# High-place one-hot rows of chunks 0 to 2: from ScalarE's own compare to TensorE's distances

## The chip, the cores and the metric

The kernel runs on all 8 cores of one Trainium2 chip, each core on its own part of the input and without any exchange. A core has five engines that run side by side, each through its own list of instructions in order: TensorE (PE in the profile; PEld is its weight load), VectorE (DVE), ScalarE (ACT), GpSimd (POOL) and SyncE (SP, which issues the DMAs). They wait for one another on semaphores. Matrix products land in PSUM, which has eight banks of 512 float32 columns; all else lies in SBUF. The metric is the device time of one execution on the slowest core, in microseconds.

## The reference

An RWKV-like layer and a layer of product-key experts share the normalised input; the result is `x + s * silu(f)`.

```python
def step(S, inp):                                   # the recurrence, token by token
    r_, w_, k_, v_, kk_, b_ = inp
    sab = jnp.einsum('bhvk,bhk->bhv', S, kk_)
    S = S * jnp.exp(w_)[:, :, None, :] + sab[..., None] * b_[:, :, None, :] + v_[..., None] * k_[:, :, None, :]
    y = jnp.einsum('bhvk,bhk->bhv', S, r_)
    return (S, y)
...
s1 = jnp.einsum('bshd,nd->bshn', q1, K1)            # the experts: 64 x 64 keys, 8 heads, 10 of them each
s2 = jnp.einsum('bshd,nd->bshn', q2, K2)
v1, i1 = jax.lax.top_k(s1, TOPK)
v2, i2 = jax.lax.top_k(s2, TOPK)
...
h = jnp.einsum('bsd,bshkd->bshk', x, w_down)
h = jax.nn.gelu(h, approximate=False) * scores
out = jnp.einsum('bshk,bshkd->bsd', h, w_up)
```

The input is 4 sequences of 2048 tokens and 256 channels.

## The kernel before

**The scan.** A core's tokens are cut into segments that are scanned together: 16 rounds of 16 steps, 256 steps in all. A step is a short cycle over three engines. DVE makes `t_kk` from the state (L1650), PE multiplies it into `ps_u` (two matmuls of 128x384), DVE multiplies `ps_u` by `behind` (L1656), and DVE adds `t_dvk` to get the next state in `ring` (L1667). POOL makes `t_dvk` from the same state meanwhile (L775, L781).

**The work beside it.** All else is put between these by hand, at numbered steps. Two rounds make a tile of 32 steps, counted 0 to 31 here. A tile's queries pick 80 experts for each of 128 tokens in the tile before (steps 0 to 27), and the experts' products follow in the tile after. Projections of the next round (`a_transpose`, `a_mix`, `a_delta`, `a_round1` to `a_round3` and so on) stand at steps 0 to 15 and again at 16 to 31; they run PE, ACT, PE, DVE in turn. So 8 tiles are scanned, numbered 0 to 7 below; a stretch ahead of the first one (the rounds' loop with `r < 0`) prepares round 0, picks the experts of the first 128 tokens and has no scan.

**The one-hot rows.** Which experts a token takes comes as 80 numbers of 12 bits, held with the 80 choices as partitions and the 128 tokens as columns. The low 5 bits and the softmax weights give small one-hot rows on DVE; the high 7 bits give rows of 128 places for each token. The 128 tokens go in 8 chunks of 16; a chunk's high rows, `oh_a`, are 80 x 2048 in float16, in one of four buffers. `weights` (PE, at steps 1, 6, 15, 16, 17, 19, 22 and 24) multiplies a chunk's rows with the small ones into `ps_s[k % 2]`, and `weigh` (DVE) takes the result. The high rows are made in three ways:

- Chunks 0 to 2 on ACT (`high_quarter`): a quarter of a chunk is four tokens. For each, `Abs` of the row of places minus the token's number, with the number as bias from `neg_hi` (L882, 80 x 128); then one `Relu` of 1 minus that over the quarter (L887, 80 x 512). Twelve quarters, at the steps of `HIGH_AT`: -3, -2, -2, -1, -1, 0, 0, 1, 2, 2, 3, 4, where -3 is step 29 of the tile before.
- Chunks 3 to 6 through PE (`distances`): two float16 matmuls of 512 columns put the distances of four tokens into a PSUM bank, `ps_a0` or `ps_h`. ACT takes their `Abs` into `oh_a` (`one_hots_from_distances`, L904), and after four of those one `Relu` over the whole chunk (L908). The sixteen quarters stand at the steps of `DISTANCES_AT`, with place 0 right behind the scan's matmuls of the step and place 1 at the end of PE's work in it. PE does not start a quarter before ACT has taken the one before (`s_taken`).
- Chunk 7 on DVE by a compare (L1375).

**What sets the order.** Each engine's list is written step by step; nothing is moved by a scheduler. A wait on PE holds all that stands behind it in PE's list, the scan's next `ps_u` among it.

Of the kernel before, what the change touches and what calls it, by code (L numbers as in the profile page):

```python
# [161 lines left out]
def build(nc, x, params, end_params, down, up, iota_e, vscratch, kept, kept_v, kept_g, out, rounds):  # L162
    tiles = rounds // 2
    with ExitStack() as ctx:
# [659 lines left out]
        def _(act):  # L824
# [47 lines left out]
            def high_quarter(u, quarter):  # L872

                k, part = HIGH_ON_ACT[quarter // 4], quarter % 4
                if quarter == 0:
                    act.wait_ge(s_selc, u + 1)
                if part == 0:
                    need(act, s_s, NCH * u + k - HIGH_BUFFERS + 1)  # L880
                for m in range(4 * part, 4 * part + 4):
                    i = sc.activation(v(oh_a[k % HIGH_BUFFERS], m * P, (1, P), n=SEL),  # L882
                                      v(iota_e16, 0, (2, P), n=SEL), ACT.Abs, bias=v(neg_hi, k * CH + m, (1, 1), n=SEL))
                i.then_inc(s_far, 1)
                act.wait_ge(s_far, len(HIGH_AT) * u + quarter + 1)
                o = v(oh_a[k % HIGH_BUFFERS], 4 * part * P, (1, 4 * P), n=SEL)
                sc.activation(o, o, ACT.Relu, bias=1.0, scale=-1.0).then_inc(s_high, 1)  # L887

            def high_at(turn, jt):

                return [(u, q) for u, gone in ((turn.t - 1, 0), (turn.t, 1)) if u in range(tiles)
                        for q, at in enumerate(HIGH_AT) if at == jt - JT * gone]

# [1290 lines left out]
```

## Time and profile before

| | |
|---|---|
| time, median of 3 runs | 1258.35 us (1256.92 to 1258.64) |
| the profiled execution's own time | 1257.66 us |
| its span on the slowest core, 6 | 1255.9 us |
| spans of the cores | 1250.4 to 1255.9 us |
| mean granted TensorE clock, cores | 0.935 to 0.940 |
| first and last `t_kk` of the scan on core 6 | 81.6 and 1178.0 us |

The span is what the profile covers, from the first instruction to the last. Each step takes 3.0 to 5.4 us in tiles 1 to 6, and a tile 137 to 139 us. The times repeat from tile to tile almost to the tenth of a microsecond, so one tile can stand for six. PE's busy time counts modelled ends of pipelined matmuls; where a stream of 16 matmuls that are each 0.27 us long takes 1.9 us, they start 0.11 us apart.

### The profile page before, as it was taken

How to read it: one execution, taken by the hardware profiler on the slowest of the kernel's cores; microseconds unless marked ns; L12 is line 12 of the kernel's file. 1: busy time of each engine (PE TensorE's matmuls, PEld its weight loads, DVE VectorE, ACT ScalarE, POOL GpSimd, SP SyncE). 2: the span in 40 equal slices, each digit the busy share in tenths (PEclk: the TensorE clock that was granted, in tenths of full speed). 3: DMA queues.
4: the chain of work that ended last, by engine and by line, in shares of the span. 5: the costliest groups of instructions: out<-in, count | busy, mean ns of one | idle time of the engine just before them, and what ended most of it. 6: DMA issues, size and time to landing. Idle time of an engine off the chain costs nothing.

```text
span 1255.9 us, 24494 instructions; the slowest of 8 cores (1250.4 to 1255.9 us)
## 1 busy us (share of the span) xinstructions
PE 1089.5 (87%) x8358; PEld 880.7 (70%) x8358; DVE 1069.6 (85%) x3548; ACT 658.3 (52%) x1512; POOL 863.5 (69%) x1160
## 2 busy tenths in 40 slices
PE   3567999889999999989989999989988998998973
PEld 2445777777777777867777777867777786876852
DVE  3878889989999889999998989998998998577348
ACT  1365554765466555565376555565466546652022
POOL 0035778777887779777877788687876888769400
PEclk9656899999999999999999999999899999999977
DMA  9310001010110102010101001010101010011340
GB/s 300 107 33 7 29 20 45 25 41 20 33 37 10 44 10 53 17 41 20 45 25 33 29 10 52 8 41 21 41 24 41 20 33 24 17 36 25 122 138 33
DMA packets 80989, 53.65 MB, mean 43 GB/s; under 512 B 51808, under 2 KB 77536, under 8 KB 80224
## 3 DMA queue, kind: packets, MB, share of 16 engines
...
## 4 chain that ended last, share of the span: by engine, by line
PE 40%; DVE 33%; ACT 11%; POOL 7%; issue 7%; DMA 1%; DVEq 0%; SPq 0%; POOLq 0%; ACTq 0%
PE ps_a L1690 11%; PE ps_f L1690 10%; PE ps_h L1690 9%; PE ps_u L1690 7%; DVE ring L1667 4%; DVE t_kk L1650 3%; PE ps_s L1690 3%; DVE ps_u L1656 2%; DVE scores L1295 2%; POOL t_dvk L775 2%; POOL zr L750 2%; DVE scores L1300 2%; DVE sel L1304 1%; DVE topi L1252 1%; POOL t_dvk L781 1%
## 5 line engine op out<-in xcount | busy, mean ns | idle before, releaser
L775 POOL TENSOR_TENSOR t_dvk<-ring,decay 128x384 f32<-128x384 f32 x256 | 232.0, 906 | 190.8 <-DVE ring L1667 190.4
L1690 PE MATMUL ps_u<-t_kk,cst 128*128 128x384 f32 x512 | 230.8, 534 | 54.6 <-DVE t_kk L1650 54.1
L1690 PEld LDWEIGHTS ps_f<-zr,cst 128*128 128x128 f32 x2048 | 244.5, 194 | 16.4 <-issue 2.1
L1690 PE MATMUL ps_f<-zr,cst 128*128 128x96 f32 x2048 | 247.9, 277 | 1.2 <-DVE zr L1424 1.2
L1656 DVE TENSOR_TENSOR ps_u<-ps_u,behind 128x384 f32<-128x384 f32 x256 | 142.3, 556 | 97.1 <-PE ps_u L1690 96.6
L750 POOL TENSOR_TENSOR zr<-ring,r_t 128x256 f32<-128x256 f32 x252 | 193.0, 781 | 0.0
L781 POOL TENSOR_TENSOR t_dvk<-t_dvk,vk 128x128 f32<-128x128 f32 x256 | 161.8, 632 | 24.8 <-POOL t_dvk L775 0.9
L1690 PEld LDWEIGHTS ps_h<-xh,wdown 128*128 128x128 f32 x1024 | 129.8, 203 | 38.0 <-ACT gh L1039 33.1
L1690 PE MATMUL ps_h<-xh,wdown 128*128 128x128 f32 x1024 | 136.4, 290 | 21.7 <-ACT gh L1039 21.4
L1690 PEld LDWEIGHTS ps_u<-t_kk,cst 128*128 128x128 f32 x512 | 85.4, 197 | 92.0 <-DVE t_kk L1650 81.5
L1650 DVE TENSOR_TENSOR t_kk<-ring,ps_k 128x384 f32<-128x384 f32 x256 | 139.7, 546 | 3.8
L1667 DVE TENSOR_TENSOR ring<-ps_u,t_dvk 128x384 f32<-128x384 f32 x256 | 139.4, 545 | 3.9 <-POOL t_dvk L781 1.0
L1690 PE MATMUL ps_h<-wup,gh 128*128 128x256 f32 x512 | 128.4, 399 | 5.2 <-DVE gh L1393 5.2
L882 ACT ACTIVATE oh_a<-iota_e,neg_hi 80x128 f16<-80x128 f16 x384 | 121.6, 388 | 0.0
L1690 PEld LDWEIGHTS ps_h<-wup,gh 128*128 128x128 f32 x512 | 100.8, 201 | 29.4 <-DVE gh L1393 10.9
L743 POOL TENSOR_TENSOR zr<-ring,k_fin 128x64 f32<-128x64 f32 (+1 forms) x192 | 116.6, 623 | 0.0
L729 POOL TENSOR_TENSOR vk<-vk,k_fin 128x256 f32<-128x256 f32 x128 | 93.3, 744 | 1.1 <-DVE k_fin L1196 1.1
L1039 ACT ACTIVATE gh<-ps_h 128x512 f32<-128x512 f32 x64 | 38.2, 598 | 91.1 <-PE ps_h L1690 90.8
L1690 PE MATMUL ps_a<-xf,cst 128*128 128x64 f32 (+2 forms) x576 | 73.2, 283 | 7.8 <-DVE xf L1157 6.2
L1690 PEld LDWEIGHTS ps_s<-oh,oh_a 80*128 80x128 f16 x2048 | 66.3, 97 | 18.2 <-issue 8.5
L1690 PEld LDWEIGHTS ps_a<-xf,cst 128*128 128x128 f32 (+1 forms) x576 | 69.9, 196 | 12.7 <-DVE xf L1157 9.2
L1690 PE MATMUL ps_s<-oh,oh_a 80*128 80x32 f16 (+1 forms) x2048 | 66.7, 184 | 0.0
...
## 6 DMA issues: line engine op xcount, KB each, us to landing
vk<-v_scratch SPq DMA_DIRECT2D x128, 128.0 KB
...
```

What stands on the lines that cost most here:

```text
L729: gp.tensor_tensor(o, o, v(k_fin[n % 2], m * TOK + q * QT + SS, (0, N), (1, SS)), ALU.mult).then_inc(s_vk, 1)
L743: i = gp.tensor_tensor(v(zr, base + 2 * ZK + i0, (STEPS, FIRST), (OT, N), (1, count)), states(STEPS * q + i0 - 1, m * HW + 2 * OWN * N, FI ...
L750: i = gp.tensor_tensor(v(zr, base + (kind - 1) * ZK, (STEPS, OWN), (OT, N), (1, STEPS)), states(STEPS * q, m * HW + (kind - 1) * OWN * N, ...
L775: gp.tensor_tensor(v(t_dvk, 0, *STATE), state_after(j - 1), of_step(decay[turn.par], j), ALU.mult).then_inc(s_pd, 1)
L781: gp.tensor_tensor(o, o, v(vk, j // STEPS * VQ + j % STEPS, (N * SS, HALVES), (STEPS, OWN), (SS, N)), ALU.add).then_inc(s_dvk, 1)
L882: i = sc.activation(v(oh_a[k % HIGH_BUFFERS], m * P, (1, P), n=SEL), v(iota_e16, 0, (2, P), n=SEL), ACT.Abs, bias=v(neg_hi, k * CH + m, (1 ...
L1039: sc.activation(v(gh, q * 512, (1, 512)), ps_h[:, :], ACT.Gelu).then_inc(s_gelu, 1)
L1295: cb.inc(ve.tensor_tensor(grid, v(posf, 16 * h, (16, 2), (1, TOPK), (0, NCAND)), c_("iota_c", 0, (0, 2), (0, TOPK), (1, NCAND)), ALU.is_eq ...
L1650: ve.tensor_tensor(v(t_kk, 0, *STATE), state_after(j - 1), of_step(before, j), ALU.mult).then_inc(s_tkk, 1)
L1656: ve.tensor_tensor(v(ps_u, 0, *STATE), v(ps_u, 0, *STATE), of_step(behind[par], j), ALU.mult).then_inc(s_ub, 1)
L1667: ve.tensor_tensor(state_after(j), v(ps_u, 0, *STATE), v(t_dvk, 0, *STATE), ALU.add).then_inc(s_state, 1)
L1690: return te.matmul(o, lhs, rhs, start=first, stop=last)
```

## The change

The ACT quarters of chunks 0 to 2 go, and with them `high_quarter`, `neg_hi`, its copy (L1014) and two semaphores. `FAR_CHUNKS` and `DISTANCES_AT` gain chunks 0 to 2: twelve more quarters of two matmuls each on PE, and on ACT twelve `Abs` of 80 x 512 from PSUM and three `Relu` of 80 x 2048 a tile. Their bank is `ps_s[1]`. The steps are (-4, 1), (-3, 1), (-2, 1), (-1, 0) for chunk 0, (0, 1), (1, 0), (1, 1), (2, 0) for chunk 1 and (2, 1), (3, 0), (3, 1), (4, 1) for chunk 2, the second number being the place.

```diff
-HIGH_ON_ACT = (0, 1, 2)
-HIGH_AT = (-3, -2, -2, -1, -1, 0, 0, 1, 2, 2, 3, 4)
-FAR_CHUNKS = (3, 4, 5, 6)
-DISTANCES_AT = ((10, 1), (12, 0), (12, 1), (13, 1), (14, 0), (14, 1), (15, 0), (15, 1),
+FAR_CHUNKS = (0, 1, 2, 3, 4, 5, 6)
+DISTANCES_AT = ((-4, 1), (-3, 1), (-2, 1), (-1, 0), (0, 1), (1, 0), (1, 1), (2, 0), (2, 1), (3, 0), (3, 1), (4, 1),
+                (10, 1), (12, 0), (12, 1), (13, 1), (14, 0), (14, 1), (15, 0), (15, 1),
...
-            return ps_a0 if k < 5 else ps_h
+            return ps_s[1] if k < 3 else ps_a0 if k < 5 else ps_h
...
-                            sc.activation(neg_hi[:, :], v(ps_s[0], 0, (1, P), n=SEL), ACT.Copy, scale=-1.0)
...
-                        for u, q in high_at(turn, jt):
-                            high_quarter(u, q)
-                        for q in distances_at(turn, jt, 1):
-                            one_hots_from_distances(t - 1, q)
+                        for place in (0, 1) if r < 0 else (1,):
+                            for u, q in distances_at(turn, jt, place):
+                                one_hots_from_distances(u, q)
...
                 if quarter == 0:
                     pe.wait_ge(s_sel, u + 1)
+                    need(pe, s_g, NCH * u)
+                if k == 3 and part == 0:
                     pe.wait_ge(s_c3, 2 * u + 2)
...
-                if by_act:
-                    pe.wait_ge(s_high, len(HIGH_AT) * u + 4 * (HIGH_ON_ACT.index(k) + 1))
+                if k == 1:
+                    pe.wait_ge(s_taken, len(DISTANCES_AT) * u + 3 * PARTS)
```

Three places show how the lists change. PE at steps 28 to 30 of a tile, before. `ps_u<-t_kk` is the scan's matmul of a step, the row of `ss` is `a_norm_by_head`, `low_k` is `a_norm_over_channels`, `pairs` the key scores and `wup` the experts' second product:

```order
L1787 MATMUL ps_a<-cst,ss 16x128
L1690 MATMUL ps_u<-t_kk,cst 128x384
L1690 MATMUL ps_a<-low_k,cst 128x128 x2
L1690 MATMUL ps_a<-cst,pairs 128x256 x2
L1690 MATMUL ps_h<-wup,gh 128x256 x2
L1690 MATMUL ps_u<-t_kk,cst 128x384
```

The same stretch of PE in the change, where `ident,hif` and `iota_e,less_one` are the two matmuls of a distance:

```order
L1760 MATMUL ps_a<-cst,ss 16x128
L1663 MATMUL ps_s<-ident,hif 80x512
L1663 MATMUL ps_s<-iota_e,less_one 80x512
L1663 MATMUL ps_u<-t_kk,cst 128x384
L1663 MATMUL ps_a<-low_k,cst 128x128 x2
L1663 MATMUL ps_a<-cst,pairs 128x256 x2
L1663 MATMUL ps_h<-wup,gh 128x256 x2
L1663 MATMUL ps_s<-ident,hif 80x512
L1663 MATMUL ps_s<-iota_e,less_one 80x512
L1663 MATMUL ps_u<-t_kk,cst 128x384
```

A distance now stands ahead of the scan's matmul in both steps. PE at steps 3 and 4, before (`zr` is the read-out of the states, `wdown` the experts' first product, `xf` is `a_round1`):

```order
L1690 MATMUL ps_u<-t_kk,cst 128x384
L1690 MATMUL ps_f<-zr,cst 128x3x32 x8
L1690 MATMUL ps_h<-xh,wdown 128x128 x8
L1690 MATMUL ps_u<-t_kk,cst 128x384
L1690 MATMUL ps_a<-xf,cst 128x64 x4
```

And in the change:

```order
L1663 MATMUL ps_u<-t_kk,cst 128x384
L1663 MATMUL ps_s<-ident,hif 80x512
L1663 MATMUL ps_s<-iota_e,less_one 80x512
L1663 MATMUL ps_f<-zr,cst 128x3x32 x8
L1663 MATMUL ps_h<-xh,wdown 128x128 x8
L1663 MATMUL ps_s<-ident,hif 80x512
L1663 MATMUL ps_s<-iota_e,less_one 80x512
L1663 MATMUL ps_u<-t_kk,cst 128x384
L1663 MATMUL ps_a<-xf,cst 128x64 x4
```

Step 3 has two distances, one on each side of the read-out and the product. ACT at steps 28 to 30, before (`pairs` are the queries, `low_k` is what `a_norm_over_channels` waits for):

```order
L862 ACTIVATE pairs<-ps_a,cst 128x128 x4
L999 COPY low_k<-ps_a 16x128
L1013 CAST hi_t<-ps_s 80x128
L1014 ACTIVATE neg_hi<-ps_s 80x128
L1015 CAST lo_t<-ps_s 80x128
L1016 ACTIVATE w_t<-ps_s 80x128
L870 COPY scores<-ps_a 128x512
L882 ACTIVATE oh_a<-iota_e,neg_hi 80x128 x4
L887 ACTIVATE oh_a<-oh_a 80x512
L870 COPY scores<-ps_a 128x512
```

And in the change:

```order
L859 ACTIVATE pairs<-ps_a,cst 128x128 x4
L879 ACTIVATE oh_a<-ps_s 80x512
L975 COPY low_k<-ps_a 16x128
L988 CAST hi_t<-ps_s 80x128
L989 CAST lo_t<-ps_s 80x128
L990 ACTIVATE w_t<-ps_s 80x128
L867 COPY scores<-ps_a 128x512
L879 ACTIVATE oh_a<-ps_s 80x512
L867 COPY scores<-ps_a 128x512
```

The first `Abs` of a distance stands ahead of the copy to `low_k`.

## Rows read from the trace of the kernel before

**Rows 1.** Page: busy time by engine, and the chain's shares by engine.

```profile
PE 1089.5 (87%) x8358; PEld 880.7 (70%) x8358; DVE 1069.6 (85%) x3548; ACT 658.3 (52%) x1512; POOL 863.5 (69%) x1160
...
PE 40%; DVE 33%; ACT 11%; POOL 7%; issue 7%; DMA 1%; DVEq 0%; SPq 0%; POOLq 0%; ACTq 0%
```

**Rows 2.** Chain of waits, tile 4, steps 3 to 9: start us, us, what.

```profile
654.09 0.46 DVE t_kk L1650
654.60 0.91 PE ps_u L1690 x2
...
659.73 3.26 PE ps_a L1690 x28
...
673.22 0.37 ACT xf L959
...
685.85 0.38 PE ps_h L1690
```

**Rows 3.** Timeline, PE, scan's matmuls, steps 29 to 4 (start, us, [idle before]).

```profile
628.79 0.91 PE L1690 MATMUL ps_u<-t_kk,cst 128*128 128x384 f32 x2
...
636.31 0.91 PE L1690 MATMUL ps_u<-t_kk,cst 128*128 128x384 f32 x2 [0.16 <-DVE t_kk L1650]
...
641.11 0.91 PE L1690 MATMUL ps_u<-t_kk,cst 128*128 128x384 f32 x2 [0.86 <-DVE t_kk L1650]
...
645.07 0.91 PE L1690 MATMUL ps_u<-t_kk,cst 128*128 128x384 f32 x2 [0.41 <-DVE t_kk L1650]
...
649.62 0.91 PE L1690 MATMUL ps_u<-t_kk,cst 128*128 128x384 f32 x2 [0.45 <-DVE t_kk L1650]
...
654.60 0.91 PE L1690 MATMUL ps_u<-t_kk,cst 128*128 128x384 f32 x2 [1.33 <-DVE t_kk L1650]
...
658.92 0.81 PE L1690 MATMUL ps_u<-t_kk,cst 128*128 128x384 f32 x2
```

**Rows 4.** Timeline, PE: a distance of chunk 3 and the scan's matmul behind it.

```profile
692.18 0.39 PE L1690 MATMUL ps_a<-ident,hif 128*80 128x512 f16 x1
...
692.64 0.81 PE L1690 MATMUL ps_u<-t_kk,cst 128*128 128x384 f32 x2
```

**Rows 5.** Timeline, PE: the next distance behind a scan's matmul, tile 0.

```profile
153.33 0.81 PE L1690 MATMUL ps_u<-t_kk,cst 128*128 128x384 f32 x2
154.22 0.41 PE L1690 MATMUL ps_a<-ident,hif 128*80 128x512 f16 x1
```

**Rows 6.** Timeline, DVE: where step 3 uses PE's result.

```profile
656.21 0.56 DVE L1656 TENSOR_TENSOR ps_u<-ps_u,behind 128x384 f32<-128x384 f32 x1
```

**Rows 7.** ACT: page's group of removed `Abs`; tile view's group of a distance's `Abs`.

```profile
L882 ACT ACTIVATE oh_a<-iota_e,neg_hi 80x128 f16<-80x128 f16 x384 | 121.6, 388 | 0.0
...
L904 ACT ACTIVATE oh_a<-ps_a x64: 574/593/595, 139.8 to 1126.6; 80x512 f16<-80x512 f32 x64
```

**Rows 8.** Timeline, ACT, step 29: the copy that `a_norm_over_channels` waits for.

```profile
629.02 0.24 ACT L999 COPY low_k<-ps_a 16x128 f32<-16x128 f32 x1
```

**Rows 9.** Timeline, DVE, ahead of the scan and in tile 0.

```profile
80.77 0.29 DVE L1207 TENSOR_TENSOR bv<-v_t,ps_a 128x128 f32<-128x128 f32 x1 [1.65 <-PE ps_a L1690]
...
88.54 0.42 DVE L1131 TENSOR_TENSOR xx<-ps_a,xnt 128x256 f32<-128x256 f32 x1 [2.40 <-ACT xnt L920]
```

**Rows 10.** Windows (length; busy PE, PEld, DVE, ACT, POOL; clock; DMA): steps 3-4, 10.

```profile
515.53:525.53 10.00, 9.41 (x62) 8.71 (x63) 8.64 (x41) 4.09 (x9) 6.20 (x9) 0.83 0.01 2
654.01:662.60 8.59, 8.00 (x62) 7.22 (x63) 8.55 (x41) 4.33 (x10) 6.21 (x9) 1.00 0.02 4
548.91:553.61 4.70, 4.66 (x37) 4.05 (x37) 3.23 (x7) 0.90 (x2) 3.74 (x6) 1.00 0.41 127
685.93:691.32 5.39, 5.39 (x30) 4.74 (x31) 2.79 (x6) 0.90 (x2) 3.73 (x6) 0.68 0.35 113
```

**Rows 11.** Timeline, PE, scan's matmuls of steps 0 and 1 of tile 7.

```profile
1055.68 0.91 PE L1690 MATMUL ps_u<-t_kk,cst 128*128 128x384 f32 x2 [0.84 <-DVE t_kk L1650]
...
1059.07 0.84 PE L1690 MATMUL ps_u<-t_kk,cst 128*128 128x384 f32 x2
```

More of the change, by code:

```diff
@@ L430, in build @@
         s_oh = sem("s_oh")
-        s_far = sem("s_far")
-        s_high = sem("s_high")
         s_dist = sem("s_dist")
@@ L545, in distances_at @@
         def distances_at(turn, jt, place):
-            return [q for q, at in enumerate(DISTANCES_AT) if turn.experts and at == (jt, place)]
+            return [(u, q) for u, gone in ((turn.t - 1, 0), (turn.t, 1)) if u in range(tiles)
+                    for q, at in enumerate(DISTANCES_AT) if at == (jt - JT * gone, place)]
         def distance_bank(k):
-            return ps_a0 if k < 5 else ps_h
+            return ps_s[1] if k < 3 else ps_a0 if k < 5 else ps_h
         def turns():
@@ L870, in scores_in @@
                 sc.copy(v(scores, 512 * half, (1, 512)), tile_bank(u)[:, :]).then_inc(s_scores, 1)
[L872 to L892, printed above, removed]
             def one_hots_from_distances(u, quarter):
@@ L912, in _ @@
                 for j in range(J):
-                    for q in distances_at(turn, turn.jt + j, 0):
-                        one_hots_from_distances(t - 1, q)
+                    if r >= 0:
+                        for u, q in distances_at(turn, turn.jt + j, 0):
+                            one_hots_from_distances(u, q)
                     if turn.silu and turn.jt + j == 0:
@@ L1039, in _ @@
                             sc.activation(v(gh, q * 512, (1, 512)), ps_h[:, :], ACT.Gelu).then_inc(s_gelu, 1)
-                        for u, q in high_at(turn, jt):
-                            high_quarter(u, q)
-                        for q in distances_at(turn, jt, 1):
-                            one_hots_from_distances(t - 1, q)
+                        for place in (0, 1) if r < 0 else (1,):
+                            for u, q in distances_at(turn, jt, place):
+                                one_hots_from_distances(u, q)
             for s in range(FIRST):
@@ L1373, in one_hots @@
                 cc.inc(ve.tensor_tensor(all_places(oh_e, ER), places(ER), over_places(lo_t, k, ER), ALU.is_equal))
-                if k not in HIGH_ON_ACT + FAR_CHUNKS:
+                if k not in FAR_CHUNKS:
                     ve.tensor_tensor(all_places(oh_a[k % HIGH_BUFFERS], P), places(P), over_places(hi_t, k, P), ALU.is_equal)
@@ L1880, in weights @@
                     o = v(ps_s[k % 2], m * ER, (1, ER))
-                    if k in HIGH_ON_ACT + FAR_CHUNKS:
+                    if k in FAR_CHUNKS:
                         lhs = v(oh_a[k % HIGH_BUFFERS], m * P, (1, P), n=SEL)
@@ L2010, in _ @@
                         mm(v(ps_u, 0, (1, SW)), c_("headones", 0, (1, P)), t_kk[:, :]).then_inc(s_u, 1)
-                    for q in distances_at(turn, turn.jt + j, 0):
-                        distances(t - 1, q)
+                    if r >= 0:
+                        for u, q in distances_at(turn, turn.jt + j, 0):
+                            distances(u, q)
                     if turn.project and j == 0:
                         if turn.experts and turn.jt:
-                            pe.wait_ge(s_taken, len(DISTANCES_AT) * (t - 1) + 2 * PARTS)
+                            pe.wait_ge(s_taken, len(DISTANCES_AT) * (t - 1) + 5 * PARTS)
                         a_transpose(n)
@@ L2057, in _ @@
                             picks(t)
+                        if r < 0:
+                            for place in (0, 1):
+                                for u, q in distances_at(turn, jt, place):
+                                    distances(u, q)
                     if turn.project and j == 10:
@@ L2063, in _ @@
                         a_bonus(n)
-                    for q in distances_at(turn, turn.jt + j, 1):
-                        distances(t - 1, q)
+                    if r >= 0:
+                        for u, q in distances_at(turn, turn.jt + j, 1):
+                            distances(u, q)
             products_by_token()
```

3 lines of the change are left out of this document (removed).

## The prediction

> **What bounds the kernel now.** I read the page first: PE is busy 87% and DVE 85% of the span, ACT 52%, and the chain that ended last lies on PE for 40%, DVE 33%, ACT 11% [rows 1]. So no engine is the bound throughout; what matters is who holds the chain in the stretch that the change touches, steps 28 to 4. The chain of waits tells it for tile 4. Up to step 3 PE waits for the others. With `t_kk` of step 3 it goes over to PE: the scan's matmul at 654.60, and from there PE without a gap through read-out, `wdown`, `a_round1` at 659.73 and on to `a_round2` of step 6; then ACT from 673.22 to the gelu, and PE again at 685.85 [rows 2]. Whatever delays PE in steps 3 to 6 delays all that follows, and nothing later gives it back, since ACT and PE only hand each other the same lateness.
>
> The second view is PE's timeline at each scan matmul: the bracket is the time that PE sat idle before it, waiting for `t_kk` [rows 3]. There is none at step 29, 0.16 at 31, 0.86 at 0, 0.41 at 1, 0.45 at 2, 1.33 at 3, none at 4. This is the cover under which added PE work can hide. It is a little larger than the bracket: a pair that waits is 0.91 long and a queued one 0.81 [rows 3], 0.10; and the matmuls ahead are shown with modelled ends some 0.16 past the moment at which a next one could start. I take 0.2 at step 29, 0.42 at 31, 1.1 at 0, 0.67 at 1, 0.71 at 2, 1.59 at 3 and nothing at 30 and 4.
>
> **What ACT gives.** The removed `Abs` were 121.6 us of ACT's time in 384 instructions [rows 7]; 96 of a distance's kind at 0.593 [rows 7] are 57, so ACT gets lighter. That is worth something only where the chain waits for ACT in these steps. In tiles 1 to 7 it doesn't: the chain enters ACT only at 673.22, behind PE [rows 2]. Tile 0 is the exception: there DVE waits 2.40 us for `xnt` [rows 9], a copy that stands behind quarters in ACT's list. That wait goes.
>
> **What a distance costs PE.** From the first matmul of one to the scan matmul behind it is 0.46 us (692.18 to 692.64) [rows 4]; that is 0.23 for each of the two. Twelve a tile are 5.5 us of PE.
>
> The Trainium skill ("TensorE: Matmul & The Clock Gate", section "Back-to-back issue gap") states that 512-column matmuls in a sustained stream come 0.131 us apart. By it a distance would take 0.26 and, in the working below, a tile would lose about 1.0 us where I get 2.1. The row differs, 0.23 apart, and I go by the row.
>
> **What a distance costs by its waits.** All distances of the three chunks share one bank, so PE must wait until ACT has taken the one before. With one at the end of a step and the next right behind the scan matmul, as at (0, 1) and (1, 0), only that matmul lies between. The trace has it: the scan matmul starts at 153.33, takes 0.65 to 0.7 of PE when queued, and the distance starts at 154.22: about 0.2 lost [rows 5]. I put 0.2 at steps 31, 1, 2 and 3. The lower bound is nothing, if ACT is prompt and PE late anyhow; the upper is about 0.6, where an `Abs` of 0.593 [rows 7] has still to begin behind other ACT work, such as a chunk's `Relu`.
> At step 28 the first `Abs` is put ahead of ACT's copy for `a_norm_over_channels` [rows 8]. It must itself wait for the distance on PE, and the copy goes from 629.02 to about 629.9, so PE, which is then 0.26 late, becomes some 0.7 late there.
>
> **The sum for a tile of 1 to 6.** I follow how late PE stands at each scan matmul, adding 0.46 a distance and the waits, and taking off the cover. Step 29: 0.46 - 0.2 = 0.26. Step 30: 0.7 + 0.46 = 1.16. Step 31: 1.16 + 0.46 - 0.42 = 1.20. Step 0: 1.20 + 0.2 + 0.46 - 1.1 = 0.76. Step 1: 0.76 + 0.46 - 0.67 = 0.55. Step 2: 0.55 + 0.2 + 0.92 - 0.71 = 0.96. Step 3: 0.96 + 0.2 + 0.92 - 1.59 = 0.49. Up to here it may stay hidden, because DVE comes to the result later than PE has it: at step 3, 656.21 [rows 6] against 654.60 + 0.91 = 655.51 [rows 3], 0.70. From step 3 on PE is the chain: step 4: 0.49 + 0.2 + 0.92 = 1.61, step 5: + 0.46 = 2.07. So a tile loses 2.1 us; without any wait for ACT the same line gives 0.26, 0.72, 0.76, 0.12, 0, 0.21, 0, 0.92, 1.38. Six tiles: 12.4 us (8.3 without the waits).
>
> **Tile 7** has no top-10 work on DVE, and PE waits for `t_kk` only at step 0 (0.84) and not at step 1 [rows 11]; I take steps 2 to 4 there as step 1. With PE the chain from step 0, its eight distances and the lateness carried in cost in full: 0.76 + 8 x 0.46 + 3 x 0.2 = 5.0 (3.7 at the least).
>
> **Tile 0 and the stretch ahead of it.** Four distances now stand in PE's list ahead of `a_bonus`, for whose result DVE already waits 1.65 us before the scan can begin [rows 9]; each waits for ACT in turn. I estimate 2.6 us later for the first `t_kk`, of which most comes back when DVE no longer waits 2.40 for `xnt`; then eight distances at the lower clock of that stretch, mostly under PE's long idle times. I take +1.5, between -2.4 (the relief alone) and +4 (no relief).
>
> **The clock.** In tile 3 the granted clock falls to its lower level for a while in steps 3 and 4, after PE's idle times of steps 0 to 3; tile 5 does the same. These steps take 10.00 us at a mean of 0.83 in tile 3, and 8.59 at 1.00 in tile 4: 1.41 each [rows 10]. With those idle times filled I expect both falls to go: -2.8 us.
>
> Together 12.4 + 5.0 + 1.5 - 2.8 = 16.1 us on the profiled execution's 1257.66: 1273.8, which I call 1274. The median of the runs shown stands 0.7 above that execution, well inside the range.
>
> **The rivals.**
> - *The waits for ACT cost nothing*, only PE's own time does: 8.3 + 3.7 + 0 - 2.8 = 9.2, so 1267. For it: cover at steps 0 to 3 is generous. Against: the wait stands in the trace in the very same arrangement [rows 5]. 0.14.
> - *More falls of the clock go.* Step 10 has them too: 5.39 us at 0.68 in tile 4 against 4.70 at 1.00 in tile 3 [rows 10], 0.7 in each of three tiles; and tile 0 might reach the upper level sooner, its 1.5 gone. That gives 1270. Against: at step 9 PE idles while it waits for ACT's gelu, which the change leaves. 0.08. The Trainium skill ("TensorE: Matmul & The Clock Gate", section "Why this matters for your kernels") speaks for this one, as it asks for PE without idle gaps so that its rate holds.
> - *The waits grow*: a distance's `Abs` finds ACT in a 1.9 us `Relu` or a gelu, and PE stands still with the scan matmul behind it, 1 us more a tile: 1282. 0.06.
> - *No change*: the two long matmuls run in the shadow of weight loads (PEld is busy 7.22 of 8.59 us in steps 3 and 4 [rows 10], so the streams there are paced by them): 1258. Against: the next scan matmul starts only 0.46 after [rows 4]. 0.04.
> - *Faster*: ACT's quarters, not PE, set the pace of steps 28 to 4. Then tile 0 gives 2.4 and the clock 2.8: 1252.5. It decides if PE comes to step 3's matmul on time and the three distances of steps 3 and 4 find cover; the chain through PE [rows 2] shows none. 0.06.
>
> My forecast has 0.62. Slower than before by over 0.2%, some 2.5 us and about what a measurement of this kernel can tell from no change, is the sum of the first three and the forecast: 0.90; within it 0.04; faster 0.06. The range leaves out the last two cases and the far end of the growing waits: 1261 to 1283.
>
> **What would show it.** In the changed profile: steps 3 and 4 of tiles 1 to 6 longer by 1.3 to 1.6 us, step 5 by 0.4 or so, the others by little; DVE's wait for PE in front of L1656 grows there and not in steps 28 to 2; PE's brackets at steps 31 to 3 shrink to little or nothing; step 4 of tiles 3 and 5 no longer apart from the other tiles. Tile 7 is longer by about 5 us in steps 0 to 4. The first `t_kk` comes about 2.6 us later, and no wait for `xnt` follows it. I am wrong if steps 3 to 5 keep their length, if the distances stand less than 0.4 us in PE's way, or if the chain in steps 28 to 4 turns out to have been ACT's.

## The result and the profile after

The changed kernel takes 1269.24 us (median of 4 runs), against 1258.47 for the kernel before on the same chip: a ratio of 1.0085, with a 95% interval of 1.0068 to 1.0102. It is slower, as forecast, and inside the range of 1261 to 1283, but by 10.8 us and not by 16. One of the four runs (1283.33 us) fell in a slower state, in which the cores of one die show a lower clock: it counts in the median, not in the ratio or in means over cores. Both mechanisms on which the forecast rests, TensorE's time and its waits, are there; the term for tile 0 has the wrong sign, and the clock term missed one place.

The page of the changed kernel (its slowest core, 7), in the order of [rows 1] with the granted clock's slices:

```profile
span 1266.1 us, 24531 instructions; the slowest of 8 cores (1262.6 to 1266.1 us)
...
PE 1115.6 (88%) x8550; PEld 893.5 (71%) x8550; DVE 1067.9 (84%) x3548; ACT 586.1 (46%) x1144; POOL 863.5 (68%) x1160
...
PEclk9779999999999999989999999989999999999976
...
PE 56%; DVE 23%; ACT 11%; issue 6%; POOL 3%; DMA 1%; DVEq 0%; SPq 0%; ACTq 0%; POOLq 0%
```

ACT is 72 us lighter and the time is longer: what its relief bought (some 2 us in tile 0, below) is small against what was lost. PE's share of the chain has gone from 40% to 56%.

**Where the time went.** Taking the starts of `t_kk` in both traces as marks, I compared all eight cores stretch by stretch. Medians over the cores of after less before, in us. The first row counts from ScalarE's first `decay` (at 63.1 us in the trace of the kernel before); what lies ahead of it, and behind the last `t_kk`, is in the row of start and end:

| stretch | measured | predicted |
|---|---|---|
| up to the first `t_kk` | +2.3 | +2.6 |
| tile 0 | -8.0 | -1.1 (with the row above: +1.5) |
| tiles 1 to 6 | +11.3 | +12.4 - 2.8 = +9.6 |
| tile 7 | +4.4 | +5.0 |
| start and end | +0.4 | 0 |
| all | +10.4 | +16.1 |

The same stretches as windows on the slowest core of each kernel. Columns: stretch, length, busy time of PE, PEld, DVE, ACT, POOL, granted clock, DMA share, GB/s. First the kernel before: tile 0, tiles 1 to 6, tile 7.

```profile
81.62:227.22 145.60, 129.47 (x899) 99.61 (x899) 127.65 (x435) 84.93 (x198) 103.37 (x138) 0.83 0.10 27
227.22:1055.09 827.87, 762.13 (x6136) 620.72 (x6136) 767.39 (x2601) 482.02 (x1113) 652.08 (x870) 0.98 0.11 30
1055.09:1177.99 122.90, 113.35 (x938) 93.38 (x939) 78.05 (x154) 54.02 (x111) 95.37 (x135) 0.97 0.18 50
```

Then the changed kernel: the same three, and to answer [rows 10], steps 3 and 4 of tiles 3 and 4 and step 10 of tiles 3 and 4.

```profile
84.48:222.09 137.61, 122.76 (x918) 95.23 (x919) 126.90 (x435) 71.20 (x137) 103.47 (x138) 0.94 0.10 29
222.09:1060.53 838.44, 788.39 (x6287) 634.81 (x6285) 766.04 (x2601) 427.65 (x834) 651.83 (x870) 0.98 0.11 29
1060.53:1187.80 127.27, 117.65 (x955) 95.49 (x955) 78.25 (x154) 50.00 (x86) 95.47 (x135) 0.97 0.18 49
514.33:524.38 10.05, 9.89 (x78) 8.44 (x77) 8.75 (x41) 4.20 (x6) 6.20 (x9) 1.00 0.01 2
655.33:665.29 9.96, 9.85 (x76) 8.45 (x77) 8.66 (x41) 4.11 (x6) 6.20 (x9) 1.00 0.01 3
548.21:554.84 6.63, 6.63 (x30) 5.97 (x31) 2.80 (x7) 0.90 (x2) 3.73 (x6) 0.55 0.29 90
689.12:693.81 4.69, 4.65 (x37) 4.04 (x37) 3.23 (x6) 0.90 (x2) 3.73 (x6) 1.00 0.39 123
```

Three things are to be read here. Tile 0 has become 8 us shorter, with added PE work in it: its clock went from 0.83 to 0.94. Steps 3 and 4 of tile 4 went from 8.59 us to 9.96, both at a clock of 1.00: this is added PE work that shows in full. The same steps of tile 3 went from 10.00 at 0.83 to 10.05 at 1.00: the same work is paid for there by the clock that no longer falls. And step 10 of tile 3, 4.70 at 1.00 before [rows 10], is now 6.63 at 0.55: a fall has come in at another place. (In tile 4 it is the other way about: 5.39 before, 4.69 now. Over all cores the falls at step 10 have become more, below.)

The chain of waits of the changed kernel through steps 3 to 5 of tile 4 (start, us, what), which answers [rows 2]:

```profile
656.04 0.58 PE ps_s L1663 x2
...
656.71 0.60 ACT oh_a L879
...
657.35 0.64 PE ps_s L1663 x2
657.99 1.76 PE ps_f L1663 x16
659.75 1.81 PE ps_h L1663 x16
661.56 0.44 PE ps_s L1663 x2
662.00 0.65 PE ps_u L1663 x2
662.65 3.09 PE ps_a L1663 x28
```

The two new kinds of cost stand in it: a distance, that of place (3, 1), in PE's own line ahead of the scan's matmul of step 4 (661.56, 0.44), and at 656.71 an `Abs` of ACT between two distances that share the bank. The scan's matmuls on PE at steps 0 and 3 have lost their brackets of [rows 3] (0.86 and 1.33), and that of step 4 has none as before:

```profile
643.09 0.81 PE L1663 MATMUL ps_u<-t_kk,cst 128*128 128x384 f32 x2
...
656.45 0.81 PE L1663 MATMUL ps_u<-t_kk,cst 128*128 128x384 f32 x2
...
661.84 0.81 PE L1663 MATMUL ps_u<-t_kk,cst 128*128 128x384 f32 x2
```

and DVE, which found PE's result ready in step 4 before, waits for it now (timeline of DVE, step 4 of tile 4, before and after):

```profile
660.01 0.54 DVE L1656 TENSOR_TENSOR ps_u<-ps_u,behind 128x384 f32<-128x384 f32 x1
```
```profile
662.68 0.57 DVE L1629 TENSOR_TENSOR ps_u<-ps_u,behind 128x384 f32<-128x384 f32 x1 [1.27 <-PE ps_u L1663]
```

The stretch ahead of the scan, PE's timeline. Two of the four distances of chunk 0 wait visibly for ACT to take the one before (1.17 and 0.71), and the product that the `bv` of [rows 9] needs comes behind the last of them, at 83.21:

```profile
80.07 0.41 PE L1663 MATMUL ps_s<-ident,hif 128*80 128x512 f16 x1 [1.17 <-ACT oh_a L879]
...
82.73 0.41 PE L1663 MATMUL ps_s<-ident,hif 128*80 128x512 f16 x1 [0.71 <-ACT oh_a L879]
...
83.21 0.38 PE L1663 MATMUL ps_a<-xxx,cst 128*128 128x128 f32 x2
```

### The profile page after: what moved, and what is told of

Same layout as the page of the kernel before. It is cut to its first block, busy times and chain, and to the rows that moved or that the text cites. A ratio compares the mean times of both kernels' runs of the same rounds, so it can differ in the third digit from the quotient of the medians.

```text
span 1266.1 us, 24531 instructions; the slowest of 8 cores (1262.6 to 1266.1 us)
## 1 busy us (share of the span) xinstructions
PE 1115.6 (88%) x8550; PEld 893.5 (71%) x8550; DVE 1067.9 (84%) x3548; ACT 586.1 (46%) x1144; POOL 863.5 (68%) x1160
## 4 chain that ended last, share of the span: by engine, by line
PE 56%; DVE 23%; ACT 11%; issue 6%; POOL 3%; DMA 1%; DVEq 0%; SPq 0%; ACTq 0%; POOLq 0%
PE ps_h L1663 15%; PE ps_a L1663 13%; PE ps_f L1663 13%; PE ps_u L1663 8%; PE ps_s L1663 6%; DVE ring L1640 2%; DVE t_kk L1623 2%; DVE scores L1268 2%; ACT oh_a L879 2%; DVE ps_u L1629 1%; DVE scores L1273 1%; DVE sel L1277 1%; ACT oh_a L883 1%; DMA gh<-in_iota 1%; POOL t_dvk L772 1%
## 5 line engine op out<-in xcount | busy, mean ns | idle before, releaser
L1663 PEld LDWEIGHTS ps_f<-zr,cst 128*128 128x128 f32 x2048 | 241.5, 192 | 14.4 <-issue 1.6
L1663 PE MATMUL ps_u<-t_kk,cst 128*128 128x384 f32 x512 | 219.7, 511 | 33.7 <-DVE t_kk L1623 33.0
L1663 PE MATMUL ps_f<-zr,cst 128*128 128x96 f32 x2048 | 245.0, 275 | 1.2 <-DVE zr L1397 1.2
L1663 PEld LDWEIGHTS ps_u<-t_kk,cst 128*128 128x128 f32 x512 | 88.0, 193 | 71.2 <-DVE t_kk L1623 53.7
L1663 PEld LDWEIGHTS ps_h<-wup,gh 128*128 128x128 f32 x512 | 101.2, 202 | 29.6 <-DVE gh L1366 11.3
L883 ACT ACTIVATE oh_a<-oh_a 80x2048 f16<-80x2048 f16 x56 | 107.0, 1911 | 1.8
L879 ACT ACTIVATE oh_a<-ps_s 80x512 f16<-80x512 f32 x96 | 56.8, 591 | 81.2 <-PE ps_s L1663 81.1
```

The costliest lines, as they stand in the source:

```text
L879: sc.activation(v(rows, part * 512, (1, 512), n=SEL), v(distance_bank(k), 0, (1, 512), n=SEL), ACT.Abs).then_inc(s_taken, 1)
L883: sc.activation(rows[:, :], rows[:, :], ACT.Relu, bias=1.0, scale=-1.0).then_inc(s_near, 1)
L1663: return te.matmul(o, lhs, rhs, start=first, stop=last)
```

## Experiments

Theories after the comparison. *Clock*: tile 0 got shorter because the added products keep TensorE's clock up there. *Relief*: it got shorter because ACT has less to do. For tiles 1 to 6: *PE time* (the distances stand in PE's way at steps 3 and 4) against *waits* (PE stands still until ACT has emptied the bank). All the experiments were compared with runs of the kernel before on the same chip; the three sets ran on three chips. In the table, "mean core" is the mean span of all eight cores, "slowest" that of the slowest core; for the kernel before these are 1253.5 and 1256.5 in the first set of runs (e1 to e4), 1252.7 and 1256.4 in the second (e5 to e9), 1252.6 and 1255.4 in the third.

| kernel | median us | ratio, 95% interval | mean core | slowest |
|---|---|---|---|---|
| changed | 1269.24 | 1.0085 (1.0068 to 1.0102) | 1264.5 | 1267.0 |
| e1_pe_only | 1271.17 | 1.0098 (1.0083 to 1.0113) | 1265.0 | 1269.0 |
| e2_fill0 | 1257.38 | 0.9986 (0.9977 to 0.9995) | 1250.5 | 1254.9 |
| e3_dist0 | 1257.33 | 0.9986 (0.9977 to 0.9996) | 1249.8 | 1254.5 |
| e4_act_relief | 1258.20 | 0.9994 (0.9977 to 1.0012) | 1252.2 | 1256.9 |
| e5_two | 1258.59 | 1.0004 (0.9993 to 1.0014) | 1252.7 | 1256.3 |
| e7_warm | 1244.38 | 0.9892 (0.9877 to 0.9907) | 1240.1 | 1242.5 |
| e8_warm0 | 1244.52 | 0.9892 (0.9876 to 0.9909) | 1240.6 | 1242.5 |
| e9_after_warm | 1258.96 | 1.0003 (0.9992 to 1.0014) | 1254.8 | 1256.7 |
| e10_pe_warm | 1254.68 | 0.9980 (0.9971 to 0.9989) | 1251.1 | 1253.3 |
| e11_best | 1240.56 | 0.9870 (0.9855 to 0.9884) | 1236.6 | 1238.7 |
| e12_seven | 1243.95 | 0.9896 (0.9881 to 0.9911) | 1239.5 | 1242.2 |

For these the tables of the order were rewritten so that each tile can have its own way of making chunks 0 to 2: `FAR_OF` gives the chunks that come by distances, `ACT_OF` those from ScalarE's quarters, `FILL_OF` the places of pairs of products that nobody reads. With the same way in all tiles they give the order of the kernel before or of the changed one.

**Tile 0: clock or relief.** Three kernels: PE's pairs without ACT's relief (e2), both, in tile 0 alone (e3), and ACT's relief without PE's pairs (e4), which leaves the high rows of chunks 0 to 2 out, so that their part of the gathered output is missing.

```diff
 e2_fill0:
+FAR_OF = lambda u: ()
+ACT_OF = lambda u: (0, 1, 2)
+FILL_OF = lambda u: ((-4,1),(-3,1),(-2,1),(-1,0),(0,1),(1,0),(1,1),(2,0),(2,1),(3,0),(3,1),(4,1)) if u == 0 else ()
+            def fill(u, q):
+                mm(v(ps_s[1], 0, (1, 512), n=SEL), hif16[:, :], v(ident16, 4 * q, (1, 4), (0, P)), True, False)
+                mm(v(ps_s[1], 0, (1, 512), n=SEL), less_one16[:, :], v(iota_e16, 0, (0, 4), (2, P)), False, True)
 e3_dist0:
+FAR_OF = lambda u: (0, 1, 2) if u == 0 else ()
+ACT_OF = lambda u: () if u == 0 else (0, 1, 2)
 e4_act_relief:
+FAR_OF = lambda u: ()
+ACT_OF = lambda u: ()
+            for i in range(3):
+                ve.memset(oh_a[i][:, :], 0.0)
```

> ScalarE's quarters stay for every tile, and TensorE's twelve pairs of products are added for tile 0 alone, read by nobody. Theory clock: tile 0 loses 5 to 6 us and the stretch ahead of it gains 1 to 2, so 1253 to 1255, with the low-clock time between 75 and 215 us falling from 46 to about 20. Theory relief: tile 0 keeps its length, the clock what it was, 1258 to 1260.

> Chunks 0 to 2 come by distances for tile 0 alone, and from ScalarE's quarters for tiles 1 to 7. If the time of the changed kernel is a sum over tiles, this takes its part of the stretch ahead (+2.3) and of tile 0 (-8.0) and none of the rest: 1258.4 - 5.7 = 1252.7, in 1251.5 to 1254.5. If the gain of tile 0 needs the later tiles' way as well (its last steps already hold products and rows for tile 1), 1254 to 1257.

> The rows of chunks 0 to 2 are not made at all (zeros are written once at the start, so that part of the gathered output is left out): ScalarE has neither quarters nor distances' rows, TensorE nothing new. Theory clock: tile 0 loses only what step 1 waited for the copy of xnt, 2.0 to 3.0 us; the low-clock time stays above 35 us; the other tiles within 0.3 each; 1254.5 to 1257. Theory relief: tile 0 loses 7 to 8, 1248 to 1251. For tiles 1 to 6, theory waits also says that ScalarE's quarters cost nothing there before: no change.

Relief falls as the main cause. With ACT freed and PE as before (e4), tile 0 loses the 2.0 us of step 1, little else that is steady (2.5 to 3.5 in all on cores 4 to 7), and the clock stays where it was: windows of 75 to 215 us on core 5, first the kernel before, then the changed kernel, then e4.

```profile
75.00:215.00 140.00, 121.99 (x873) 94.98 (x873) 122.41 (x429) 80.45 (x185) 96.74 (x129) 0.83 0.10 27
```
```profile
75.00:215.00 140.00, 120.51 (x920) 92.40 (x919) 128.33 (x437) 72.84 (x140) 101.54 (x135) 0.96 0.10 27
```
```profile
75.00:215.00 140.00, 122.44 (x874) 95.22 (x875) 122.89 (x429) 59.02 (x126) 96.98 (x128) 0.83 0.10 27
```

Over the eight cores the same window has 0.80 to 0.84 before, 0.93 to 0.96 after, and no more than 0.86 in e4. With PE's pairs and an ACT as busy as ever (e2) it has 0.86 to 0.96, and tile 0 is 5.1 us shorter (median of the cores). So the clock theory holds. But all three expected times were missed: e2 took 1257.4 and not 1253 to 1255, e3 1257.3 and not 1252.7, and e4 1258.2 and not 1254.5 to 1257. The largest piece of the gain is one step, 7, which takes 7.6 to 8.1 us on all eight cores before and 4.3 on those where the clock doesn't fall in it. It doesn't fall on 6 of 8 cores in the changed kernel's profile, on 5 in that of e2, on 3 in that of e3, although e3 has the changed kernel's order up to step 27. e2's slowest core, 4, is one where it does (step 7 of tile 0 lies here at the lower level of 1.2 GHz from end to end):

```profile
115.70:123.26 7.56, 4.81 (x13) 2.56 (x11) 4.39 (x25) 4.24 (x11) 0.88 (x2) 0.50 0.04 4
```

The mean core of e2 and e3 has gained 3.0 and 3.6 us, the slowest one, which is the time, 1.6 and 2.0. In e4 they have gained 1.3 and lost 0.4. A gain that comes to some of the cores is worth little in a program that ends with its slowest core.

**Tiles 1 to 6: PE's time or the waits.** e1 has PE's pairs in every tile, without the waits for ACT, and ACT's quarters as before. e5 leaves chunk 2 to ACT.

```diff
 e1_pe_only:
+ACT_OF = lambda u: (0, 1, 2)
+FILL_OF = lambda u: ((-4,1),(-3,1),(-2,1),(-1,0),(0,1),(1,0),(1,1),(2,0),(2,1),(3,0),(3,1),(4,1))
 e5_two:
+FAR_OF = lambda u: (0, 1)
+ACT_OF = lambda u: (2,)
+QUARTERS_AT = {0: (-3, -2, -2, -1), 1: (-1, 0, 0, 1), 2: (2, 2, 3, 4)}
```

> This kernel keeps ScalarE's twelve quarters and their waits as in the kernel before, and only adds TensorE's twelve pairs of distance products per tile, at the places that the change gives them, into a bank that nobody reads. Theory PE time (the loss in tiles 1 to 6 is TensorE's own time at steps 2 to 4, no matter who writes the rows): step 4 of tiles 1 to 6 gains 1.3 us where it had no clock fall, tiles 1 to 6 together 8 to 11, tile 7 3 to 4.5. Theory waits (the loss is matmuls waiting for ScalarE's Abs and Relu): tiles 1 to 6 gain under 3 in all. On tile 0, theory clock (the added columns keep TensorE's clock up in the stretch where it was low): tile 0 loses 5 to 6, all of it outside step 1, the low-clock time falls from 46 to about 20 us. Theory relief (tile 0's 8 us come from ScalarE having less to do): tile 0 stays within 1 us. By clock and PE time the whole comes to 1262 to 1270, by relief and PE time to 1270 to 1276.

> Chunks 0 and 1 come by distances as in the changed kernel, chunk 2 from ScalarE's quarters as in the kernel before (its four pairs of products at steps 2 to 4 are gone, and ScalarE's quarters stand at steps 2, 2, 3, 4). Theory path (chunk 2's pairs lie in steps 3 and 4, where TensorE sets the end, those of chunks 0 and 1 in idle time of TensorE): step 4 of tiles 1 to 6 at full clock returns from 6.20 to about 4.8 us, step 6 from 5.39 to 4.9; tile 7 gains 1.5 to 2.5 instead of 4.4; the stretch ahead and tile 0 stay as in the changed kernel; 1253 to 1258. Theory waits (each pair that waits for ScalarE costs its 0.2 us wherever it stands): half of the gain of tiles 1 to 6 stays, 1260 to 1264.

Of e1, 1262 to 1270 was expected, and 1271.2 came. Its tile 0 lost 2.6 us (median of the cores) and not 5 to 6, as step 7 is long on five cores, and its step 4 gained half of what the theory of PE time alone says. Steps 3 and 4, then step 10 of tile 4 in e1:

```profile
660.35:669.59 9.24, 9.09 (x68) 7.78 (x67) 8.65 (x42) 4.98 (x11) 6.20 (x9) 1.00 0.01 4
693.40:699.31 5.91, 5.91 (x35) 5.32 (x36) 2.80 (x6) 0.90 (x2) 3.73 (x6) 0.71 0.32 103
```

8.59, 9.24 and 9.96 us, all at a clock of 1.00: of the 1.37 that the changed kernel adds, 0.65 is PE's time and 0.72 comes with the waits for ACT (e1 also keeps ACT's quarters where the changed kernel has its `Abs`). That e1 is none the faster lies in the clock: on 47 of 48 (six tiles, eight cores) step 10 takes more than the 4.69 us that it has at full clock, against 23 of 48 before and 31 of 48 in the changed kernel; step 26 takes 5.00 us in the mean, against 4.37 in both. By this run alone waits and clock stay mixed; the next group parts them.

In e5, steps 3 and 4, and then 10, of tile 4:

```profile
651.29:660.01 8.72, 8.65 (x72) 7.75 (x71) 8.67 (x42) 7.63 (x18) 6.21 (x9) 1.00 0.01 4
683.33:688.94 5.61, 5.61 (x32) 4.95 (x33) 2.80 (x6) 0.90 (x2) 3.74 (x6) 0.70 0.33 105
```

Step 4 is back at 4.8 to 4.9 us in all 48 cases and step 6 at a median of 4.9: without chunk 2's pairs, which lie in steps 2 to 4, tiles 1 to 6 lose nothing there, so the pairs of chunks 0 and 1 cost nothing by themselves. Their waits are hidden with them, against the theory that a wait costs wherever it stands. The time, 1258.6, lies between the 1253 to 1258 of the path theory and the 1260 to 1264 of the waits, since two clock terms went the other way: step 10 is long in 33 of 48, and step 7 of tile 0 is long (7.6 to 8.1) on all eight cores. That points to the pairs of chunk 2, which cost most in the other tiles, as the ones that hold the clock up in tile 0; a profile of each is too little to call it shown.

**The clock taken out.** The falls at steps 3 and 10 follow idle time of PE: 1.3 us ahead of step 3's scan matmul [rows 3], and in step 9 a stand while ACT makes `gh` (tile 4 of the kernel before):

```profile
685.85 2.55 PE L1690 MATMUL ps_h<-xh,wdown 128*128 128x128 f32 x16 [2.88 <-ACT gh L1039]
```

If idle time is the cause, pairs that nobody reads, put there, must make the falls go. e7 does that to the kernel before, e8 to e3, e9 to the changed kernel, e10 to e1. A place is (step, part of it): 0 and 1 as in the table of the change, 2 right ahead of the products of `wdown` or `wup`; each pair goes into a bank that is free there.

```diff
 e7_warm:
+FILL_OF = lambda u: ((-1, 1),) + 2 * ((2, 1),) + 4 * ((9, 2),) + 2 * ((11, 1),) + ((25, 2),) if u else 3 * ((-1, 1),) + 3 * ((0, 1),) + 2 * ((1, 1),) + 2 * ((2, 1),) + 4 * ((5, 1),) + 6 * ((7, 1),) + 3 * ((11, 1),) + ((25, 2),)
+            def fill(u, q):
+                at = FILL_OF(u)[q][0]
+                o = ps_s[1] if at < 5 and u > 0 else ps_f if at < 12 else ps_s[0]
...
+                mm(v(o, 0, (1, 512), n=SEL), hif16[:, :], v(ident16, 4 * (q % 32), (1, 4), (0, P)), True, False)
+                mm(v(o, 0, (1, 512), n=SEL), less_one16[:, :], v(iota_e16, 0, (0, 4), (2, P)), False, True)
 e8_warm0:
+FAR_OF = lambda u: (0, 1, 2) if u == 0 else ()
+FILL_OF = lambda u: ((-1, 1),) + 2 * ((2, 1),) + 4 * ((9, 2),) + 2 * ((11, 1),) + ((25, 2),) if u else ((-1, 1),) + 3 * ((0, 1),) + 2 * ((2, 1),) + 4 * ((5, 1),) + 6 * ((7, 1),) + 3 * ((11, 1),) + ((25, 2),)
 e9_after_warm:
+FAR_OF = lambda u: (0, 1, 2)
+FILL_OF = lambda u: 4 * ((9, 2),) + 2 * ((11, 1),) + ((25, 2),) if u else ((-1, 1),) + 3 * ((0, 1),) + 2 * ((2, 1),) + 4 * ((5, 1),) + 6 * ((7, 1),) + 3 * ((11, 1),) + ((25, 2),)
 e10_pe_warm:
+ACT_OF = lambda u: (0, 1, 2)
+FILL_OF = lambda u: ((-4,1),(-3,1),(-2,1),(-1,0),(0,1),(1,0),(1,1),(2,0),(2,1),(3,0),(3,1),(4,1)) + 4 * ((9, 2),) + 2 * ((11, 1),) + ((25, 2),) if u else ((-4,1),(-3,1),(-2,1),(-1,0),(0,1),(1,0),(1,1),(2,0),(2,1),(3,0),(3,1),(4,1)) + 2 * ((0, 1),) + 2 * ((2, 1),) + 4 * ((5, 1),) + 6 * ((7, 1),) + 3 * ((11, 1),) + ((25, 2),)
```

> The kernel before (ScalarE's quarters for every tile), with pairs of products that nobody reads put where TensorE stood idle, into banks that are free there: per tile 1 ahead of step 0, 2 ahead of step 3, 4 in step 9, 2 ahead of step 12, 1 in step 25; in tile 0 25 in all, in its idle time ahead of steps 0 to 3, 6, 8 and 12 and in step 25. Theory clock (TensorE's clock falls because it stood idle shortly before, and products without use keep it up): the falls at steps 3, 10 and 25 of tiles 1 to 6 go, worth 0.59, 0.38 and 0.13 us per tile less 0.18 that steps 3 and 5 gave back, 5.5 in all; step 7 of tile 0 is 4.3 us instead of 7.9 on every core, tile 0 loses 6 to 7; the whole 1246 to 1250. Theory relief: no gain, 1257 to 1262. If the clock falls by something else than TensorE's idle time (a limit of power), the falls move to other steps and the time stays within 0.5%.

> As the kernel with the idle time filled, but with chunks 0 to 2 of tile 0 by distances: by the theory of the sum it loses a further 2.6 us in step 1 of tile 0 (no wait for the copy of xnt) and gains 1.5 to 2 in the stretch ahead: 0.5 to 1 us faster than the one with ScalarE's quarters in tile 0, 1245 to 1249.

> The changed kernel, with pairs that nobody reads in TensorE's idle time: per tile 4 in step 9, 2 ahead of step 12, 1 in step 25, and in tile 0 also ahead of steps 0, 1, 3, 6 and 8. If the falls of the clock at steps 10 and 25 of the changed kernel come from the idle time ahead of them, they go: 0.90 and 0.13 us per tile, 6 in all, and what tiles 1 to 6 then cost more than the same kernel with ScalarE's quarters is TensorE's time and its waits alone, 1.37 at step 4 and 0.44 at step 6, 10.9 in all: 1260 to 1264. If the falls are not tied to idle time, 1267 to 1271.

> ScalarE's quarters for every tile, TensorE's twelve pairs of every tile at the places of the change, read by nobody and without a wait for ScalarE, and the idle time filled as in the kernel e9_after_warm. Against e9_after_warm, at the same clock, only the waits of the pairs for ScalarE are gone. Theory PE time and waits (at step 4 of tiles 1 to 6, 0.64 of the 1.37 us is TensorE's time and 0.73 its waits for Abs): steps 3 to 6 of tiles 1 to 6 gain 1.1 to 1.2 us per tile on the kernel before at full clock instead of 1.9, so 6.5 to 7 in all against 11.2, and the whole stands at 1251 to 1255. Theory PE time alone: no difference from e9_after_warm in tiles 1 to 7, 1256 to 1259.

e7 is 1.1% faster than the kernel before with the same useful work, 1.6 us better than the 1246 to 1250 expected. Its page's clock, then its tile 0, step 7 of it, and tiles 1 to 6:

```profile
PEclk9779999999999999999999999999999999999976
```
```profile
83.33:221.63 138.30, 126.60 (x943) 96.31 (x943) 127.05 (x434) 84.29 (x196) 103.17 (x138) 0.96 0.10 29
117.34:121.67 4.33, 4.17 (x19) 2.17 (x18) 4.30 (x26) 3.56 (x11) 0.87 (x2) 1.00 0.00 0
221.63:1043.45 821.82, 779.40 (x6257) 623.02 (x6256) 768.88 (x2602) 481.60 (x1113) 651.99 (x870) 1.00 0.11 30
```

Step 7 of tile 0 is 4.3 us on all eight cores, step 4 is at 4.8 to 5.1 and step 10 at 4.7 in all 48 cases; tiles 1 to 6 take 6 us less than before, tile 0 7.4 less, with ScalarE's quarters untouched. The Trainium skill ("TensorE: Matmul & The Clock Gate", section "Why this matters for your kernels") warns that longer idle gaps between TensorE's bursts drop its rate mid-kernel. The traces agree that idle time does it: with the gaps filled the clock is 0.96 against 0.83 in the window of 75 to 215 us and 1.00 against 0.98 in tiles 1 to 6. e8 was to be 0.5 to 1 us faster than e7 and is equal: it takes off 2.6 us at step 1 where e7 takes 1.0, and an excess of 1.1 of e7 in step 5 of tile 0, and gives them back at step 10 of tile 0 (0.65) and in the stretch ahead (2.9 later than before, e7 1.0).

With the falls out of the way the change can be measured at one clock. Tiles 1 to 6 and steps 3 and 4 of tile 4 in e9 (as changed, with waits for ACT), then steps 3 and 4 in e10 (the same pairs without waits):

```profile
220.40:1053.94 833.54, 797.78 (x6371) 634.35 (x6369) 766.90 (x2601) 428.22 (x834) 651.77 (x870) 1.00 0.11 29
650.78:660.75 9.97, 9.85 (x76) 8.45 (x77) 8.67 (x41) 4.12 (x6) 6.20 (x9) 1.00 0.01 3
```
```profile
651.48:660.73 9.25, 9.08 (x68) 7.78 (x67) 8.66 (x41) 5.00 (x11) 6.21 (x9) 1.00 0.00 2
```

Per tile, mean over 48, steps 3 to 6 together take 1.91 us more in e9 than in e7, and 1.18 more in e10: PE's time 1.18, waits 0.73. For six tiles that is 11.4, of which 4.4 waits. e9 as a whole stands 14.4 us behind e8 (15.0 behind e12 below, of another set, which lacks two pairs of e8 that cost 0.8 in tile 7): that is the price of the change in tiles 1 to 7 at full clock. e9 came out 1 us better than expected, e10 as expected: both theories of the loss are true, in parts of about three to two.

**What is left of it.** e11 and e12 take e8's way (distances in tile 0 only) without the two pairs ahead of step 3 in tile 7, and e11 also puts the distances of steps 30 and 31 of the stretch ahead, two of the four, and the pair that nobody reads there behind `a_bonus`.

```diff
 e11_best, against e12_seven:
                         if r < 0:
                             for place in (0, 1):
                                 for u, q in distances_at(turn, jt, place):
-                                    distances(u, q)
-                                for u, q in fills_at(turn, jt, place):
-                                    fill(u, q)
+                                    if jt < 30:
+                                        distances(u, q)
 ...
                     if turn.project and j == 14:
                         a_bonus(n)
+                    if r < 0:
+                        for jt in turn.slots(j):
+                            for place in (0, 1):
+                                for u, q in distances_at(turn, jt, place):
+                                    if jt >= 30:
+                                        distances(u, q)
+                                for u, q in fills_at(turn, jt, place):
+                                    fill(u, q)
```

> As e8_warm0 (chunks 0 to 2 by distances in tile 0 alone, idle time filled), with the two pairs ahead of step 3 left out in tile 7 (they cost 0.22 and 0.59 us there), and the distances and fills of steps 30 and 31 of the stretch ahead put behind the a_bonus product, so that the first step waits less for it. By the sum: tile 7 loses 0.8, the stretch ahead 0.7 to 1.5 of its 2.9; 1242 to 1243.5 against 1244.4. If the stretch ahead isn't set by a_bonus, only tile 7's part: 1243.5.

> As e11_best without the change to the stretch ahead: tile 7 loses 0.8 us against e8_warm0, 1243.3 to 1244.

e12 is as expected. e11 took 1240.56 us, 1.4 less than the 1242 to 1243.5 expected: the stretch ahead is 0.5 us longer than before in place of 2.8. DVE's wait for `a_bonus`, 1.65 before [rows 9] and 2.16 in the changed kernel, is now 0.41:

```profile
79.54 0.29 DVE L1243 TENSOR_TENSOR bv<-v_t,ps_a 128x128 f32<-128x128 f32 x1 [0.41 <-PE ps_a L1726]
```

So most of the delay comes from products that stand in front of `a_bonus`, and it is fair to put the +2.3 of the changed kernel down to its four distances there. e11 is the fastest kernel of this study: 1.3% faster than the one before and some 2.1% faster than the changed one (ratios 0.9870 and 1.0085, each to the kernel before on its chip).

## Why the prediction was right, and where it failed

- **Who holds the chain.** PE from step 3 on, nothing given back later: shown. PE's share of the chain rose to 56%, step 4 is 6.2 to 6.3 us in all 48 cases, and at one clock (e9 against e7) steps 7 to 28 have the lengths that they have without the change, but for 0.05 us at one of them.
- **ACT's relief is worth nothing in tiles 1 to 7 and the wait for `xnt` in tile 0.** Shown by e4: without any of that work on ACT the kernel takes the time of the one before (0.9977 to 1.0012), and step 1 of tile 0 loses 2.0 us (2.6 in e3, 2.4 predicted).
- **PE's time and the waits in a tile.** A distance stands 0.44 us in PE's way (661.56 to 662.00), 0.46 predicted. The Trainium skill ("TensorE: Matmul & The Clock Gate", section "Back-to-back issue gap") has 0.131 us for one 512-column matmul of a sustained stream, which makes an estimate of 0.26 for the two. The trace does not agree: in e7 four pairs right behind one another, at full clock, still start 0.44 us apart (674.90, 675.34, 675.78, 676.23), and the measurement decides:

```profile
674.90 0.38 PE L1726 MATMUL ps_f<-ident,hif 128*80 128x512 f16 x1
675.12 0.39 PE L1726 MATMUL ps_f<-iota_e,less_one 128*80 128x512 f16 x1
675.34 0.38 PE L1726 MATMUL ps_f<-ident,hif 128*80 128x512 f16 x1
```

The forecast's line of lateness can be held against the traces step by step. Measured is by how much later than in e7 the scan's matmul starts behind the start of its `t_kk` (medians of 48, in us; at step 5 with the 1.35 or 0.65 by which `t_kk` itself has come later):

| step | 29 | 30 | 31 | 0 | 1 | 2 | 3 | 4 | 5 |
|---|---|---|---|---|---|---|---|---|---|
| forecast | 0.26 | 1.16 | 1.20 | 0.76 | 0.55 | 0.96 | 0.49 | 1.61 | 2.07 |
| e9 less e7 | 0.34 | 0.98 | 1.10 | 0.66 | 0.43 | 0.91 | 0.54 | 1.60 | 1.85 |
| forecast without waits | 0.26 | 0.72 | 0.76 | 0.12 | 0 | 0.21 | 0 | 0.92 | 1.38 |
| e10 less e7 | 0.34 | 0.68 | 0.80 | 0.11 | 0 | 0.28 | 0 | 0.88 | 1.15 |

So the mechanism was right and not only its sum. By e10 and e9 a tile's loss at one clock is 1.18 of PE time and 0.73 of waits; predicted 1.38 and 0.69. Six tiles: 11.4 for 12.4. One detail missed: the 0.46 of the last distance did not show in step 5 but in step 6 (a median of 5.39 for 4.95). In step 5 DVE's wait for PE does grow, from 0.99 us to 1.49 in tile 4, but the `oh` that stands between this wait and `ring` on DVE takes less (0.71 to 0.97 us in 41 of 48 cases before, 0.41 to 0.47 in all 48 now) and hides the delay for one step. Why it is shorter was not tested. Tile 4 before, then after:

```profile
665.93 0.96 DVE L1379 TENSOR_TENSOR oh<-oh_e,w_t 80x512 f16<-80x512 f16 x1
```
```profile
669.12 0.47 DVE L1352 TENSOR_TENSOR oh<-oh_e,w_t 80x512 f16<-80x512 f16 x1
```

- **Tile 7.** 4.4 for 5.0; steps 1 to 5 give 0.13, 1.45, 0.67, 1.54 and 0.39.
- **The stretch ahead.** +2.3 for +2.6, with the cause named: e11, with two of the four distances moved, is only 0.5 later than before.
- **The clock in tiles 1 to 6: the term of -2.8 was mis-sized.** The falls at steps 3 and 4 are gone, as forecast (18 of 48 before, none after; by steps 3 to 6 of the kernel before and of e7 they cost 0.56 us a tile, 3.4 in all). But step 10 is now long in 31 of 48 instead of 23, up to 6.6 us instead of 5.7, which costs 0.52 a tile, 3.1 in all. Measured, the clock is worth about -0.1 there (11.3 less 11.4). The prediction had seen the falls at step 10 and asked only whether they would go; it did not ask whether a fall that is prevented at step 3 comes back later.
- **Tile 0: this is the term that failed.** "+1.5" with the stretch ahead came to 2.3 - 8.0 = -5.7. The relief accounts for 2.6 of the 8.0 (step 1); the other 5.4 are the clock, and e2, with the pairs and without the relief, loses 5.1 in all. The prediction put tile 0's distances "at the lower clock of that stretch" and treated that clock as given; only a rival considered that it might rise, and priced it at 1.5, the very cost of the added work. It never read how many microseconds of tile 0 lie at the lower level: 140 us at a mean of 0.83 are some 48 us at half speed, and step 7 alone, 8.13 us on the core that the prediction read, needs 4.3.

The sum with the measured terms: 11.4 - 0.1 + 4.4 - 5.7 + 0.4 = 10.4. Of the 5.7 us between this and the forecast, tile 0 makes -7.2, the clock of tiles 1 to 6 +2.7, and the sizes of the steps and of tile 7 with start and end -1.2. The time would lie in the range with either of these two misses alone; but that it comes within 5 us of the forecast is luck in part, as they offset each other. What stays open: why the fall at step 7 of tile 0 spares six cores in one profile and three in another with the same order up to there.
